# A fused attention mixer and mixture of experts: five places for x, and another order of the mixer's instructions

### What is the reference?

```python
x = x + attention(layernorm(x))            # x: 32 x 16 x 16 x 192, f32
#   q, k, v = split(xn @ w_qkv); q, k = relu(q) + 1e-6, relu(k) + 1e-6
#   kv  = einsum('bhnwd,bhnwe->bhnde', k, v)        # per piece n of 16, 12 heads of 16
#   kv  = einsum('ij,bhjde->bhide', w_piece, kv)    # mixes the 16 pieces
#   out = einsum('bhnwd,bhnde->bhnwe', q, kv) @ w_out + b_out
t = tokens(x); h = layernorm(t)
logits = h @ W_router + expert_bias; the best 2 of 8 experts for each token
t = t + shared_expert(h) + sum over the 2 of softmax weight * expert(h)   # silu(h@Wg)*(h@Wu)@Wd, 192->384->192
```

### What was edited?

- x has five places in SBUF in place of four, and each batch of it is loaded three steps ahead in place of two. To make room, the zero source of the table's first fill moves into unused partitions of `kvbd` (32 partitions in place of 128), and a few small tiles share the memory of others.
- On TensorE the mixing of a batch is cut in two halves. The transpose of the next x and the ranks stand between the halves; they stood after and ahead of the whole mixing.
- On ScalarE the square root for the first normalisation comes first in the step, the copy and high part of the transposed x come ahead of all ten scalings, and the copies of the second transpose and of the attended rows come after five scalings in place of seven.
- The copy of 64 columns behind the normalised x (`xn`) goes from GpSimd to ScalarE, and the low part of one more kind of expert weight (every fourth step) from GpSimd to VectorE.
- On VectorE the list is in another order: both sets of statistics come early, and most of the routing work comes after or between the two masks.

The diff, without the hunks that only rename slots or tiles:

```diff
@@ -35,8 +35,8 @@
 ROUTED_TILES = 2 * TOKENS // P + E
 TABLE = E * REGION + E * P
 ENTRY = 16
-ZERO_RUN, ZERO_PARTS = 40, 5
-FILL = TABLE // (P * ZERO_RUN)
+FILL_ROWS, ZERO_RUN, ZERO_PARTS = 32, 160, 5
+FILL = TABLE // (FILL_ROWS * ZERO_RUN)
 TILES = TOKENS // P
 ALL_TILES = ROUTED_TILES + TILES
 EPS_IN, EPS_LN, EPS_ATTN = 1e-6, 1e-5, 1e-6
...
@@ -158,7 +160,7 @@
         region_e = sb("region_e", [P, E])
 
 
-        xin = sb("xin", [P, 4, J * C])
+        xin = sb("xin", [P, 5, J * C])
         bn = sb("bn", [P, J, 6])
         mv = sb("mv", [P, 2, J, 2])
         eps = sb("eps", [P, 2])
@@ -172,7 +174,8 @@
         vs = sb("vs", [P, J, C])
         vx = sb("vx", [P, J, PIECES, C])
         qs = sb("qs", [HALF, 2, 2, 2 * TOK + WIDTH])
-        kvbd = sb("kvbd", [HALF, 2, PIECES, HALF])
+        kvbd_rows = sb("kvbd", [P, 2, PIECES, HALF])
+        kvbd = kvbd_rows[0:HALF]
         oh = sb("oh", [P, 2, TOK], F32R)
         ol = sb("ol", [P, 2, TOK], F32R)
         res = sb("res", [P, J * C])
...
@@ -448,11 +448,12 @@
                     rows = batch_rows(xn2_rows, s, -3)
                     sp.dma_start(rows[:, :, 0:C], xn2[:, :, :]).then_inc(xn2_out, 16)
                     sp.dma_start(rows[:, :, C:CX], xn2[:, :, P:C]).then_inc(xn2_out, 16)
-                if batches(s, 2):
-
-                    reach(sp, res_ok, s.n(2 - 4 + 1))
-                    sp.dma_start(xin[:, s.slot(2, 4), :].rearrange("p (j c) -> p j c", j=J),
-                                 batch_rows(x_rows, s, 2)).then_inc(x_in[s.slot(2, 4)], 16)
+                for k in (2, 3) if s.number() == -1 else (3,):
+                    if batches(s, k):
+                        slot = s.slot(k, 5)
+                        reach(sp, res_ok, s.n(k - 5 + 1))
+                        sp.dma_start(xin[:, slot, :].rearrange("p (j c) -> p j c", j=J),
+                                     batch_rows(x_rows, s, k)).then_inc(x_in[slot], 16)
                 if batches(s, -2):
                     reach(sp, res_ok, s.n(-2 + 1))
                     sp.dma_start(batch_rows(res_rows, s, -2), res[:, :].rearrange("p (j c) -> p j c", j=J)).then_inc(res_out, 16)
@@ -462,8 +463,8 @@
                     if s.number() == 0:
                         sp.wait_ge(zero_made, 1)
                     runs = slice(s.number() * ZERO_RUN // ZERO_PARTS, (s.number() + 1) * ZERO_RUN // ZERO_PARTS)
-                    sp.dma_start(table.rearrange("(p n q) o -> p n (q o)", p=P, n=ZERO_RUN)[:, runs, :],
-                                 zero_u.unsqueeze(1).to_broadcast([P, ZERO_RUN // ZERO_PARTS, zero_run])).then_inc(table_zero, 16)
+                    sp.dma_start(table.rearrange("(p n q) o -> p n (q o)", p=FILL_ROWS, n=ZERO_RUN)[:, runs, :],
+                                 zero_u.unsqueeze(1).to_broadcast([FILL_ROWS, ZERO_RUN // ZERO_PARTS, zero_run])).then_inc(table_zero, 16)
                 if s.number() == BATCH:
                     sp.wait_ge(mix_ok[1], BATCH)
                     for part in range(U):
@@ -588,17 +589,10 @@
                     ins = pool.tensor_scalar(vx[:, :, i, :], vs[:, :, :], piece[:, i:i + 1], 1.0, ALU.mult, ALU.mult)
                 ins.then_inc(vx_pool, 1)
 
-            def repeat_last(rows, ready, done, s, k):
-
-                reach_alone(pool, pool_passed, (ready, s.n(k + 1)))
-                copy_on(pool, rows[:, :, C:CX], rows[:, :, P:C]).then_inc(done, 1)
-
             def step_a(s):
-                if batches(s, 1):
-                    repeat_last(xn, xn_ok, xn_twice, s, 1)
                 if batches(s, 0):
                     scale_v(s, 0)
-                if parts(s, 0) and s.slot(0, U) != 2:
+                if parts(s, 0) and s.slot(0, U) < 2:
                     split_low(pool, pool_passed, s, 0)
                 if batches(s, -4) and not counts_late(s):
                     count_rows(pool, pool_passed, s, -4)
...
@@ -749,7 +743,7 @@
                 reach(dve, proj_ok, s.n(k + 1))
                 reach(dve, res_out, s.linear(16 * U, 16 * (s.u + k)))
                 reach(dve, xn2_ok, s.n(k))
-                dve.tensor_tensor(res[:, :], xin[:, s.slot(k, 4), :], proj_ps, ALU.add).then_inc(res_ok, 1)
+                dve.tensor_tensor(res[:, :], xin[:, s.slot(k, 5), :], proj_ps, ALU.add).then_inc(res_ok, 1)
 
             def statistics2(s, k):
                 reach(dve, res_ok, s.n(k + 1))
@@ -840,19 +834,18 @@
                 if s.number() == 0:
                     dve.wait_ge(small_in, 16 * 10)
 
-                for k, stage in ((-3, moments2), (-3, invert2), (-3, normalise2), (-5, store_gap),
-                                 (1, statistics), (-2, split_o),
-                                 (1, moments), (0, q_map), (1, invert), (-4, add_bias), (-5, add_region), (1, normalise),
-                                 (-4, largest), (-5, own_ranks), (-1, lambda s, k: own_heads(s, k, 0)), (-4, experts),
-                                 (-5, sum_places), (0, k_map), (-1, lambda s, k: own_heads(s, k, 1)),
-                                 (1, split_x_low), (-4, one_hot),
+                for k, stage in ((-3, moments2), (1, statistics), (1, moments), (-3, invert2), (-3, normalise2), (-5, store_gap),
+                                 (1, invert), (1, normalise), (0, q_map), (-2, split_o), (-4, add_bias),
+                                 (-4, largest), (-1, lambda s, k: own_heads(s, k, 0)), (-5, add_region), (-4, experts),
+                                 (-5, own_ranks), (-5, sum_places), (-1, lambda s, k: own_heads(s, k, 1)),
+                                 (1, split_x_low), (0, k_map), (-4, one_hot),
                                  (-2, residual), (-2, statistics2)):
                     if batches(s, k):
                         stage(s, k)
                     if stage is split_o:
                         for part in shared_parts(s, dve):
                             split_low(dve, dve_passed, part, 0)
-                    if stage is residual and parts(s, 0) and s.slot(0, U) == 2:
+                    if stage is residual and parts(s, 0) and s.slot(0, U) >= 2:
 
                         split_low(dve, dve_passed, s, 0)
                     if stage is one_hot and batches(s, -4) and counts_late(s):
@@ -973,6 +966,12 @@
                 reach(act, q_ps_ok, s.n(k))
                 act.activation(xh[:, :, :], xt[:, :, :], ACT.Copy).then_inc(xh_ok, 1)
 
+            def spread1(s, k):
+
+                reach(act, mv_ok, s.n(k + 1))
+                reach(act, rstd_ok, s.n(k))
+                act.activation(std1[:, :], mv[:, s.slot(k, 2), :, 1], ACT.Sqrt, scale=1.0 + EPS_LN, bias=eps[:, 0:1]).then_inc(std_ok, 1)
+
             def scale_v(s, first, last):
                 for i in range(first, last):
                     ins = act.activation(vx[:, :, i, :], vs[:, :, :], ACT.Copy, scale=piece[:, i:i + 1])
@@ -990,7 +989,22 @@
                     reach_alone(act, act_passed, (raw_in, s.linear(16 * 7, 16 * arrived)))
                 act.activation(high, src, ACT.Copy).then_inc(high_ok, 1)
 
+            def copy_attended(s, k):
+                reach(act, orow_ok, s.n(k + 1))
+                reach(act, xt_ps_ok, at_most(s.n(k + 2 + 1), BATCH))
+                attended = orow_ps.rearrange("p (j c) -> p j c", j=J)
+                act.activation(o_rows[:, :, 0:C], attended, ACT.Copy)
+                act.activation(o_rows[:, :, C:CX], attended[:, :, P:C], ACT.Copy).then_inc(orow_copied, 1)
+
+            def copy_x2t(s, k):
+                reach(act, x2_ps_ok, s.n(k + 1))
+                reach(act, xl_ok, at_most(s.n(k + 4 + 1), BATCH))
+                act.activation(x2t[:, 0, :], xt_ps[:, 0, :], ACT.Copy)
+                act.activation(x2t[0:CB, 1, :], xt_ps[0:CB, 1, :], ACT.Copy).then_inc(x2t_ok, 1)
+
             def step_a(s):
+                if batches(s, 1):
+                    spread1(s, 1)
                 if batches(s, -2):
                     reach(act, o_ps_ok, s.n(-2 + 1))
                     reach(act, proj_ok, s.n(-2))
@@ -1005,43 +1019,33 @@
                         ins = act.activation(vs[:, j, :], kv_ps[j][:, C:2 * C], ACT.Copy)
                     ins.then_inc(v_ok, 1)
                 if batches(s, 1):
-                    reach(act, mv_ok, s.n(1 + 1))
-                    reach(act, rstd_ok, s.n(1))
-                    act.activation(std1[:, :], mv[:, s.slot(1, 2), :, 1], ACT.Sqrt, scale=1.0 + EPS_LN, bias=eps[:, 0:1]).then_inc(std_ok, 1)
+                    reach(act, xn_ok, s.n(1 + 1))
+                    act.activation(xn[:, :, C:CX], xn[:, :, P:C], ACT.Copy).then_inc(xn_twice, 1)
                 if parts(s, 0):
                     split_part(s, 0)
                 for part in shared_parts(s, act):
                     split_part(part, 0)
+                if batches(s, 1):
+                    copy_xt(s, 1)
+                    split_x_high(s, 1)
                 if batches(s, 0):
                     reach(act, v_ok, s.n(0 + 1))
                     reach(act, mix_ok[1], s.n(0))
```

(79 more changed lines are left out.)

### Where does the old version spend its time?

One profiled execution on the slowest core, in us unless ns is written; L12 is line 12 of the kernel. 1 busy time (PEld: TensorE's weight loads), 2 busy tenths in 40 slices (PEclk: granted clock), 3 DMA queues, 4 the chain that ended last, 5 costly groups with the idle time before them and its releaser, 6 DMA issues.

```text
span 1167.2 us, 31379 instructions
## 1 busy us (share of the span) xinstructions
PE 1049.5 (90%) x8681; PEld 911.0 (78%) x8682; DVE 833.6 (71%) x2261; ACT 573.8 (49%) x1378; POOL 611.3 (52%) x904
## 2 busy tenths in 40 slices
PE   2999999999999985399999999999999999999997
PEld 2666665666666653399999999899999999999997
DVE  4688788888888778255555555555555568888888
ACT  2777776777767763133333333333333333433332
POOL 3358888888888876455555555555555530000000
PEclk9999999999999996699999999999999999999999
DMA  2442222222322222122222222222222225555554
GB/s 56 134 134 73 80 84 71 66 72 79 88 63 73 76 68 74 39 65 69 65 67 68 67 68 67 68 67 68 63 67 68 67 67 172 168 166 165 163 166 126
DMA packets 144165, 102.85 MB, mean 88 GB/s; under 512 B 62226, under 2 KB 137300, under 8 KB 144084
## 3 DMA queue, kind: packets, MB, share of 16 engines
q1 hardware_dynamic: 126932, 69.56, 22.0%
q0 software_dynamic: 17152, 32.27, 9.0%
HBM read 62.11 MB, written 39.65 MB: 87 GB/s over the span
## 4 chain that ended last, share of the span: by engine, by line
PE 55%; issue 3%; DMA 1%; DVE 0%; POOL 0%; ACT 0%; SPq 0%; POOLq 0%; DVEq 0%
PE bank L1076 31%; PE bank L1244 15%; PE bank L1255 6%; PE bank L1222 4%; DMA y_rows<-vx,tile_dest 1%; DMA vx<-xn_rows,tile_ids 0%; DMA vx<-xn_rows 0%; POOL table L578 0%; DVE ol L911 0%; ACT oh L1055 0%; DVE vx L936 0%; DVE vx L951 0%; DVE vx L924 0%; DVE vx L946 0%; DVE xl L915 0%
## 5 line engine op out<-in xcount | busy, mean ns | idle before, releaser
L1055 ACT ACTIVATE oh<-bank 128x384 fp32r<-128x384 f32 x200 | 98.2, 491 | 320.0 <-PE bank L1255 318.3
L626 POOL DMA_INDIRECT y_rows<-vx,tile_dest x136 | 133.7, 983 | 169.1 <-DMA y_rows<-vx,tile_dest 108.5
L978 ACT ACTIVATE vx<-vs,piece 128x384 f32<-128x384 f32 x320 | 175.0, 606 | 76.1 <-PE bank L1119 76.1
L931 DVE TENSOR_TENSOR vx<-vx,bank 128x384 f32<-128x384 f32 x200 | 110.8, 554 | 139.4 <-ACT vx L1064 119.2
L1244 PE MATMUL bank<-wd,oh 128*128 (+1 forms) x600 | 175.7, 347 | 2.4 <-DVE ol L911 2.3
L1076 PE MATMUL bank<-wa_h,xh 128*128 (+1 forms) x400 | 153.8, 384 | 26.0 <-issue 26.0
L578 POOL DMA_INDIRECT table<-ids,place x128 | 127.1, 993 | 56.3 <-issue 31.1
L619 POOL DMA_INDIRECT vx<-xn_rows,tile_ids x133 | 128.0, 963 | 48.2 <-issue 38.1
L1064 ACT ACTIVATE vx<-bank 128x384 f32<-128x384 f32 x200 | 98.3, 492 | 99.7 <-PE bank L1076 99.7
L911 DVE TENSOR_TENSOR ol<-bank,oh 128x384 fp32r<-128x384 f32 x200 | 111.5, 557 | 42.7 <-ACT oh L1055 40.0
L946 DVE TENSOR_REDUCE vx<-bank 128x192 f32<-128x384 f32 x200 | 111.4, 557 | 38.7 <-PE bank L1244 38.7
(11 more groups left out here) (192 smaller groups left out, 2275.1 us busy)
## 6 DMA issues: line engine op xcount, KB each, us to landing
vx<-y_rows SPq DMA_DIRECT2D x64, 192.0 KB, 2.5
vx<-xn_rows SPq DMA_DIRECT2D x64, 128.0 KB, 2.2
xin<-in_x_dram SPq DMA_DIRECT2D x32, 192.0 KB, 2.5
res_rows<-res SPq DMA_DIRECT2D x32, 192.0 KB, 2.7
xn_rows<-xn SPq DMA_DIRECT2D x32, 192.0 KB
xin<-res_rows SPq DMA_DIRECT2D x64, 96.0 KB, 2.1
out_dram<-vx SPq DMA_DIRECT2D x64, 96.0 KB, 1.7
table<-fill SPq DMA_DIRECT2D x5, 832.0 KB, 5.0
```

What stands on the lines that cost most here:

```text
L626: pool.indirect_dma_start(y_rows, bass.IndirectOffsetOnAxis(ap=tile_dest[:, slot:slot + 1], axis=0), yo[:, slot, :], None).then_inc(y_put[ ...
L978: ins = act.activation(vx[:, :, i, :], vs[:, :, :], ACT.Copy, scale=piece[:, i:i + 1])
```

### What were the times without the change?

| What | Value |
| --- | --- |
| time of three runs, median | 1167.34 us (1167.33 to 1167.49) |
| the profiled execution, its own time | 1169.01 us |
| its span in the profile | 1167.2 us |
| busy over the span: PE, DVE, ACT, POOL | 90%, 71%, 49%, 52% |
| scalings of v on ScalarE (L978), each | 606 ns |
| scalings of v on GpSimd (L588), each | 686 ns |
| masking the mixed kv to its heads on DVE (L733), each of two per batch | 1740 ns |
| scatter into the table on GpSimd (L578), each of four per batch | 993 ns |

### Faster or slower?

New time over old: 1.0111, so slower.

| What | Before | After |
| --- | --- | --- |
| median of four runs | 1167.41 us (1167.33 to 1168.25) | 1181.33 us (1175.01 to 1187.38) |
| ratio, 95% interval | | 1.0111 (1.0078 to 1.0144) |
| the profiled execution: its time, its span | 1169.01, 1167.2 us | 1175.01, 1173.2 us |

The four runs after the change lie 12 us apart, those before it 1 us. The other three were not profiled. Their mean granted clock over the span was 0.957 to 0.960, against 0.963 in this one and 0.974 to 0.976 in the runs of the kernel before.

What follows compares the result with a forecast made beforehand. The prediction took TensorE to set the pace of the mixer's 13.2 us steps. Steps of about 12.7 us, 0.5 us won in each of some 30, save 15 us, giving 1152 us, range 1139 to 1165 us.

Steps and rivals of the forecast that it cites:

- The mechanism of the gain: Mixer stage: copies moved into ScalarE's idle 2.5 us per step and off GpSimd save 0.5 us per step, 15 us.
- both waits of TensorE: Mixer stage: TensorE idles 17.1 us before the attended rows' transpose and 6.6 us before x's, 0.95 us per step together.
- The 12.3 us of TensorE's work per step: Mixer stage: TensorE, busy 46.50 of 50 us, sets the pace of the 13.2 us step.
- the sum of costs: Mixer stage: VectorE's added work and remaining root wait keep the gain at 15 us, of 28 us at most.
- VectorE's load: Mixer stage: VectorE, busy 11.5 us per step, takes one more weight part every fourth step, near 0.25 us per step.
- its share of the wait for the square roots: Mixer stage: VectorE waits 1.6 us per step for a square root; part stays, around three scalings on ScalarE.
- The other side: Mixer stage: late ranks or second mask on VectorE cost TensorE 0.2 us net per step, 1173 us; slower overall: chance 0.08.

### Why was the prediction wrong?

**The mechanism of the gain was right, and its size too small.** I expected both waits of TensorE (0.95 us per step, for ScalarE's copies and for the column copy on GpSimd) to shrink and steps to fall from 13.2 to 12.7 us. Undisturbed steps fell to 12.2 us on average, and many took 11.9. The 12.3 us of TensorE's work per step that I read off its busy time was no floor either: two steps in a row took 23.75 us, 11.9 us each. Why the same matmuls showed more busy time before stays open. Where GpSimd filled its six copies with a constant by memset, and so read nothing from SBUF for them (other data), the steps took 12.0 us and a single run of the kernel 1134 us.

**The step that failed is the sum of costs.** I put the price on VectorE's load and on its share of the wait for the square roots, and left every VectorE instruction at the length that the old rows gave it: what GpSimd's work beside them in the new order would add I put at nothing, without a reason. The main cause of the measured outcome is that one of them did not keep it: VectorE's subtraction that gives the low part of x reads both inputs from SBUF, and where GpSimd's scalings of v, which read SBUF too, began just ahead of it, it waited for up to seven of GpSimd's instructions. It took 3.3 to 4.8 us in place of 0.68 in seven steps of the profiled execution. Those seven steps cost 33 us, against some 23 us that the new order saved over the same 24 steps. With one more wait, which lets GpSimd scale only after that subtraction, the changed kernel took 1156.5 us in place of 1181.3 us, and every subtraction 0.68 to 0.72 us. With the scalings forced to start late, six subtractions took 3.8 to 4.9 us and the kernel 1174.5 us; with memsets, which read nothing, at the same late start none took over 0.69 us.

The sign was there before the change. The subtraction lasted up to 1.42 us then, and a small VectorE instruction behind it (`hot`, 128x32, both inputs in SBUF) up to 1.56 us in place of 0.17, beside GpSimd's scaling and split:

```profile
L810 DVE TENSOR_TENSOR hot<-iota_e,top_i x32: 172/186/1557, 75.5 to 459.5; 128x32 f32<-128x32 f32 x32
```

**Why the change brought it about.** Before, the subtraction came some 2.5 us after the first scaling, when one or two of six were left, and the worst one took 1.4 us. VectorE had the copies of `ks` (0.60 us) ahead of the second mask; the new list has them behind the subtraction, so that the mask begins 0.06 us behind the end of the mixing and, with GpSimd on time, the scalings begin only 1.53 us ahead of the subtraction; this is read from the timelines, and no run put `ks` back. And the steps became as short as GpSimd's own work, about 12 us. GpSimd then begins its scalings late in some steps, held by its scatters, and just ahead of the subtraction: by 0.10 or 0.11 us in six of the seven long ones, by 0.42 us in the seventh. With five scalings on GpSimd in place of six it began at least 1.0 us ahead in every step from the third on, with one long subtraction, of 2.0 us, and 1151.3 us. That small differences in the start make the spread of 12 us over four runs is argued and not shown; the slower runs had the lower mean clock (0.957 to 0.960 against 0.963), as more stops would give.

**The other side was named, with another reason.** I gave the ranks or the second mask coming late on VectorE as the strongest way to lose, 0.2 us per step and 1173 us. VectorE did come late, but through this one instruction, and by 2.6 to 4.1 us in seven steps. That the ranks bound TensorE does not show among its longest waits.

**A cost that I had not counted at all is the clock.** After six of the seven long subtractions TensorE's granted clock was at 1.2 GHz for some 3 to 7 us: its mean was 0.95 from 100 to 430 us, and 1.00 before. The seventh gives the price. The subtractions from 110.27 and from 162.52 us took 3.28 and 3.27 us; after the first the clock fell to 0.50 and the step took 15.9 us, after the second it stayed at 1.00 and the step took 14.5 us. In the disturbed step from 238.69 us the subtraction lost 4.1 us and the step took 17.3 us, 5.1 us more than the mean of the undisturbed ones. The Trainium skill, page "TensorE: Matmul & The Clock Gate", Part 1, says that the lower rate is the default and that activity releases it; the rows agree in that matmuls at the lower clock (530 ns in place of 340 in the step from 238.69 us) come right behind a stop.

The Trainium skill, page "SBUF — State Buffer", section "Who interferes with whom", says that a VectorE instruction with two SBUF inputs contends with a GpSimd instruction that reads SBUF, and not with one that only writes it. The runs agree: 4.8 us beside the scalings, at most 0.69 us beside memsets. The Trainium skill, page "SBUF — State Buffer", section "Summary: rules for kernel authors", says that the second to issue blocks until the first finishes; here the measurement goes further, as the subtraction waited for six or seven GpSimd instructions in a row and not for one.

### What carries over to other kernels?

Before an instruction of VectorE with two SBUF inputs is moved, look for the GpSimd instructions that will then run beside it: the length that a profile shows for it holds only for its old neighbours. A run of back-to-back GpSimd instructions is the costly neighbour, and here most of the long waits began just behind its start; a wait that sets the order, or a little less work on GpSimd, was worth 25 to 30 us. A step that becomes as short as the work of an engine that was not its bottleneck will drift against it, and its mean then hides a few very long steps.

### What did the runs show of the hardware that was not expected?

- Who wins can turn on hundredths of a microsecond: with the scalings starting 0.11 us ahead the subtraction took 3.83 us, with 0.29 us ahead 0.83 us, in the same kernel; in the changed kernel itself starts of 0.07 and 0.14 us ahead did no harm (0.68 us), and starts of 0.10 and 0.11 us gave from 1.6 to 4.8 us. It is not only the start of the run: one subtraction 0.42 us behind it took 3.51 us and one 0.44 us behind it 1.03 us, and with five scalings one 1.33 us behind it took 2.04 us. What settles it, these runs do not show. In the steps where it began 1.53 us behind them it started at once (0.68 to 0.74 us), and GpSimd's next scaling took 1.1 us in place of 0.58.
- It isn't only the form with two SBUF tensors: VectorE's normalisation `xn<-res`, a TENSOR_SCALAR with one tensor input in SBUF, took 2.50 us for its two instructions beside GpSimd's scalings and split, and 0.67 us alone.
- VectorE's masking of kv, with one input in PSUM and one in SBUF, kept its length beside the scalings: all 64 took 1.73 to 1.76 us.
